# A decoder layer on one core: the step order written out as a string, and the layer norm's last operation on ScalarE

**Profile.** One profiled execution on the slowest core, in us unless ns is written; L12 is line 12 of the kernel. 1 busy time (PEld: TensorE's weight loads), 2 busy tenths in 40 slices (PEclk: granted clock), 3 DMA queues, 4 the chain that ended last, 5 costly groups with the idle time before them and its releaser, 6 DMA issues.

```text
span 330.3 us, 6395 instructions
## 1 busy us (share of the span) xinstructions
PE 272.4 (82%) x2445; PEld 127.8 (39%) x2458; DVE 237.7 (72%) x522; ACT 167.7 (51%) x220; POOL 136.5 (41%) x203
## 2 busy tenths in 40 slices
PE   6799788887988978997978997996987777991891
PEld 2396343332533443432533362443424323350540
DVE  6489878976889799758996838396447943553476
ACT  4471576679838667689368879103551045110000
POOL 7174373335634454105132335537214280068033
PEclk9799999999999999999999999799679997597596
DMA  3834251001501251003000010100003001000000
GB/s 85 225 100 109 70 152 35 3 4 48 142 8 33 67 144 49 8 2 95 7 4 0 3 52 0 50 0 6 32 0 98 0 5 34 1 0 17 15 1 32
DMA packets 19918, 14.32 MB, mean 43 GB/s; under 512 B 2704, under 2 KB 19888, under 8 KB 19888
## 3 DMA queue, kind: packets, MB, share of 16 engines
q1 hardware_dynamic: 19584, 13.66, 15.4%
q10 hardware_dynamic: 304, 0.26, 0.3%
HBM read 2.58 MB, written 1.05 MB: 11 GB/s over the span
## 4 chain that ended last, share of the span: by engine, by line
PE 43%; DVE 31%; ACT 9%; POOL 8%; issue 5%; DMA 2%; SPq 1%; ACTq 1%; DVEq 0%; POOLq 0%
PE banks L1297 9%; DVE peaks L986 6%; PE banks L1130 5%; DVE xpeaks L1000 5%; POOL yw L784 5%; PE banks L1317 4%; ACT probs L884 4%; PE banks L1122 4%; DVE peaks L994 4%; PE banks L1118 4%; PE banks L1347 3%; DVE normed L961 3%; PE banks L1279 3%; PE banks L1229 3%; DVE yw L1091 2%
## 5 line engine op out<-in xcount | busy, mean ns | idle before, releaser
L986 DVE TENSOR_REDUCE peaks<-banks 128x2 f32<-128x768 f32 (+3 forms) x77 | 83.1, 1120 | 18.1 <-PE banks L1234 17.8
L884 ACT ACTIVATE probs<-banks 128x1024 f32<-128x1024 f32 x80 | 79.7, 1026 | 27.0 <-PE banks L1279 24.7
L773 POOL TENSOR_SCALAR_AFFINE_SELECT probs<-probs 128x512 f32<-128x512 f32 (+1 forms) x80 | 43.9, 548 | 78.0 <-ACT probs L884 77.8
L784 POOL TENSOR_TENSOR yw<-yw 128x512 f32<-128x512 f32 (+2 forms) x42 | 34.5, 821 | 49.2 <-DVE yw L1091 30.6
L1297 PE MATMUL banks<-probs,v_s 128*18 128x256 f32 (+3 forms) x512 | 43.3, 444 | 0.7 <-POOL probs L773 0.5
L891 ACT ACTIVATE xprobs<-banks 77x1024 f32<-77x1024 f32 x32 | 31.2, 1017 | 16.3 <-PE banks L1307 16.0
L1347 PE MATMUL banks<-expert_w_s,normed_t 128*128 128x512 f32 x64 | 34.5, 657 | 5.2 <-DVE yw L1091 4.1
L1279 PE MATMUL banks<-q_stack,k_stack 64*128 64x512 bf16 (+3 forms) x256 | 30.4, 301 | 7.0 <-ACT probs L884 3.1
L1229 PE MATMUL banks<-causal_slot,pick_slot 64*128 64x128 bf16 (+2 forms) x308 | 25.5, 243 | 6.6 <-ACT probs L884 2.8
L1234 PE MATMUL banks<-k_stack,q_stack 62*128 62x128 bf16 (+3 forms) x224 | 27.7, 296 | 0.0
L1091 DVE TENSOR_TENSOR yw<-banks,g_comb 128x512 f32<-128x512 f32 x32 | 21.0, 685 | 7.1 <-PE banks L1347 4.3
(11 more groups left out here) (161 smaller groups left out, 409.0 us busy)
## 6 DMA issues: line engine op xcount, KB each, us to landing
q_stack<-parts_q SPq DMA_DIRECT2D x24, 128.0 KB, 2.4
k_stack<-parts_k SPq DMA_DIRECT2D x24, 128.0 KB, 2.4
xq_stack<-parts_x SPq DMA_DIRECT2D x24, 128.0 KB, 2.4
state<-in_x SPq DMA_DIRECT2D x4, 256.0 KB, 5.0
out<-state SPq DMA_DIRECT2D x4, 256.0 KB, 2.3
expert_w_s<-in_expert_w SPq DMA_DIRECT2D x1, 512.0 KB, 4.4
xk_stack<-parts_x SPq DMA_DIRECT2D x6, 77.0 KB
q_stack<-peaks_t ACTq DMA_DIRECT2D x16, 8.0 KB
```

The lines of the kernel that those rows point to most:

```text
L773: gp.affine_select(out=v, in_=v, compare_op=ALU.is_ge, fill=0.0, base=0, pattern=pattern, channel_multiplier=-1).then_inc(causal_done, 1)
L784: link(gp.tensor_tensor(y[:, 0:n], y[:, 0:n], y[:, n:2 * n], ALU.add))
L884: ac.activation(probs[:, grp % 2, 2 * u:2 * u + 2, :], both_banks(step), ACT.Exp, scale=SCALE).then_inc(taken_of(step), 1)
L986: ve.tensor_reduce(peaks[:, f, t, heads[0]:heads[0] + n].rearrange("p a s -> p s a"), both_banks(step)[:, :, 0:n * width].rearrange("p s ( ...
```

**Old kernel.**

| | before |
|---|---|
| time, median of 2 runs | 330.68 us |
| profiled execution: its own time, its span | 332.64 us, 330.3 us |
| PE busy | 272.4 us (82%) |
| DVE busy | 237.7 us (72%) |
| ACT busy | 167.7 us (51%) |
| POOL busy | 136.5 us (41%) |
| normed on DVE, L961 x48 | 16.5 us, mean 445 ns |
| rstd on POOL, L733 x12 | 12.6 us, mean 1047 ns |
| warm matmuls in the planned steps, L1150 x65 | 20.8 us, mean 427 ns |
| mean granted TensorE clock | 0.93 |
| chain that ended last, by engine | PE 43%, DVE 31%, ACT 9%, POOL 8%, issue 5% |

**Computes.**

```python
def _layernorm(x, axis=-1, eps=1e-05):
    m = jnp.mean(x, axis=axis, keepdims=True)
    v = jnp.var(x, axis=axis, keepdims=True)
    return (x - m) / jnp.sqrt(v + eps)

x = x + _L0_attn_ref(_layernorm(x, axis=-1), L0_attn_Wq, ..., L0_attn_bp)
x = x + _L0_xattn_ref(_layernorm(x, axis=-1), ctx_1024, ctx_1024, mask_Bx1x1xS2_bk0, ...)
x = x + _L0_ffn_ref(_layernorm(x, axis=-1), L0_ffn_gate_W, ..., L0_ffn_expert_b)
```

**Change tried.** The planner goes away. `ORDER` is now a string with one letter per step: each letter names one of eleven chains and takes the next step from it, and a digit inserts that many warm matmuls. The chains are finer than before: the peaks of the cross-attention, its scores, the experts' matmuls and the summing of the experts are chains of their own. The norm behind the cross-attention, the gate and the choice of experts now stand in the chain of the cross-attention ("c"), and the sums in another ("u"). A bank is the one released longest ago in the order of the list, where the planner went by modelled times. The end of the string, from the last cross-attention on, reads in the order: `add_attention`, one "u", `ln_stats`, `ln_norm`, two experts, warm, two experts, `turn_x`, `gate`, warm, `choose`, warm, and then two "u" that are sums.

The layer norm is computed as x * rstd + shift with shift = -mean * rstd: VectorE has one more small operation (`lowered`), GpSimd one more behind the power (`shift`), and ScalarE does the four 128 x 128 operations in place of VectorE.

```diff
-ORDER = ('scores', 'experts', 'cross', 'scale', 'peaks', 'prepare', 'attend', 'context')
+ORDER = ("52nn7nnnnnnnnnpppppppppnppppppp2pppppppp3np4nppppnppnspspsspsspsnpnpssaassappnppnpaapaaspspspsppnspaspmspsassap"
+         "xpaxpaapassnmpnppmnpspspsnpaspmsssapaapmpspapppamasmpsppsmpsnspxmsmspapxsxssanpallnallaaxapsmsxlslmlnspplpnpnpn"
+         "paypsmysapnycspyaspscpsmyapmpppyaaapmcspycpympscpmsmpcssappssalslcplcascsalscnllsaalapsmlpcppascspcyymasycymm"
+         "saycspyemppyccmypumppcpmassepeeuulaslscslaclsscueaslasllascsemlecseaacyaaacymucymcyymmucyuyccuymucmcmcemeceeuc"
+         "clll4lllleueleecyyccyuu2cyuy3c2yycuecyucecececuecuccee12eecc543c32uu2euueu2eeuueeeeuuu")
...
 def chains():
...
-    c = {name: [] for name in ORDER}
+    c = {letter: [] for letter in "npsamlyceux"}
...
-        c["scale"] += [("turn_mix", b, 0), ("add_attention", b, 0)] + norm(b, 1)
-        c["scale"] += [("project_xq", b, 0), ("split_xq", b, 0)] + [("xpeak", b, u) for u in range(len(XPEAKS))]
-        c["scale"] += [("split_xpeaks", b, 0), ("turn_xpeaks", b, 0)]
...
+        c["m"] += [("mix", b, 0), ("mix", b, 1), ("turn_mix", b, 0), ("add_attention", b, 0)] + norm(b, 1)
+        c["m"] += [("project_xq", b, 0), ("split_xq", b, 0)]
+        c["l"] += [("xpeak", b, u) for u in range(len(XPEAKS))] + [("split_xpeaks", b, 0), ("turn_xpeaks", b, 0)]
+        c["y"] += [("xscores", b, n) for n in range(PAIRS)]
...
-        c["cross"] += [("turn_mix", b, 1), ("add_attention", b, 1)]
-        c["experts"] += norm(b, 2) + [("gate", b, 0), ("choose", b, 0)] + [("expert", b, u) for u in range(3)]
-        c["experts"] += [("turn_gate", b, 0), ("expert_bias", b, 0), ("sum_experts", b, 0)]
-        for u in range(3, 2 * T):
-            c["experts"] += [("expert", b, u)] + [("sum_experts", b, u // 2)] * (u % 2)
-        c["experts"] += [("store", b, 0)]
...
+            c["c"] += [("xvalues", b, g)] + [("xmix", b, g // 2)] * (g % 2)
+        c["c"] += [("turn_mix", b, 1), ("add_attention", b, 1)] + norm(b, 2) + [("gate", b, 0), ("choose", b, 0)]
+        c["e"] += [("expert", b, u) for u in range(2 * T)]
+        c["u"] += [("turn_gate", b, 0), ("expert_bias", b, 0)] + [("sum_experts", b, t) for t in range(T)] + [("store", b, 0)]
...
 def plan():
...
+    def oldest(width):
+
+        return min(range(BANKS + 1 - width), key=lambda i: (max(released[i:i + width]), i))
+
+    for n, letter in enumerate(ORDER):
+        if letter.isdigit():
+            step = "warm", n, int(letter)
+            place[step] = oldest(1)
+            before[step] = (last[place[step]],)
+            steps.append(step)
+            continue
+        step = next(left[letter])
...
 # GpSimd, ln_stats
-                    gp.tensor_tensor(rstd[:, n], var[:, n], minus_half[:], ALU.pow).then_inc(rstd_ready, 1)
+                    link(gp.tensor_tensor(rstd[:, n], var[:, n], minus_half[:], ALU.pow))
+                    gp.tensor_tensor(shift[:, n], lowered[:, n], rstd[:, n], ALU.mult).then_inc(rstd_ready, 1)
 # ScalarE
+                elif kind == "ln_norm":
+                    n = 3 * b + k
+                    i = NORM[step]
+                    act.wait_ge(rstd_ready, STATS[("ln_stats", b, k)])
+                    if i > 2:
+                        wait_full(act, ("turn_x", *NORMS[i - 3][1:]))
+                    for t in range(T):
+                        last = ac.activation(normed[:, i % 2, t], state[:, b, t], ACT.Identity, bias=shift[:, n, t:t + 1],
+                                             scale=rstd[:, n, t:t + 1])
+                    last.then_inc(norm_ready, 1)
 # VectorE, ln_stats
-                    ve.tensor_scalar(var[:, n], moments[:, n, :, 1], LN_EPS, None, ALU.add).then_inc(var_ready, 1)
+                    ve.tensor_scalar(var[:, n], moments[:, n, :, 1], LN_EPS, None, ALU.add)
+                    ve.tensor_scalar(lowered[:, n], moments[:, n, :, 0], -1.0, None, ALU.mult).then_inc(var_ready, 1)
                 elif kind == "ln_norm":
                     n = 3 * b + k
-                    i = NORM[step]
-                    dve.wait_ge(rstd_ready, STATS[("ln_stats", b, k)])
-                    if i > 2:
-                        wait_full(dve, ("turn_x", *NORMS[i - 3][1:]))
-                    for t in range(T):
-                        last = ve.tensor_scalar(normed[:, i % 2, t], state[:, b, t], moments[:, n, t, 0:1],
-                                                rstd[:, n, t:t + 1], ALU.subtract, ALU.mult)
-                    last.then_inc(norm_ready, 1)
```

More of the change, by code:

```diff
@@ L93, in cost @@
[L93 to L113, removed]
@@ L129, in norm @@
         return [("ln_stats", b, n), ("ln_norm", b, n), ("turn_x", b, n)]
-    c = {name: [] for name in ORDER}
+    c = {letter: [] for letter in "npsamlyceux"}
     for b in range(B):
-        c["prepare"] += norm(b, 0)
+        c["n"] += norm(b, 0)
         if (b, 0) in TILED_PEAKS:
[L135 to L139, removed]
+            c["n"] += [("project_kt", b, 0), ("project_qt", b, 0)]
+        c["n"] += [("project_q", b, 0), ("project_k", b, 0), ("split_q", b, 0), ("split_k", b, 0), ("project_v", b, 0)]
@@ L140, in chains @@
         for f in range(2):
             if (b, f) in TILED_PEAKS:
-                c["peaks"] += [("tile_peak", b, (2 * f + g, i, j)) for g in range(2) for i in range(len(TILE_PEAKS))
-                               for j in range(4)]
-            else:
-                c["peaks"] += [("peak", b, (f, u)) for u in range(len(PEAKS))]
-            c["peaks"] += [("split_peaks", b, f), ("turn_peaks", b, f)]
+                c["p"] += [("tile_peak", b, (2 * f + g, i, j)) for g in range(2) for i in range(len(TILE_PEAKS))
+                           for j in range(4)]
+            else:
+                c["p"] += [("peak", b, (f, u)) for u in range(len(PEAKS))]
@@ L147, in chains @@
+            c["p"] += [("split_peaks", b, f), ("turn_peaks", b, f)]
         for g in range(GROUPS):
-            c["scores"] += [("scores", b, (g, u)) for u in range(SCORE_PAIRS)]
-            c["attend"] += [("values", b, (g, v)) for v in range(len(VALUES))]
-            c["attend"] += [("take_mix", b, g // 2), ("mix", b, g // 2)] * (g % 2)
-        c["scale"] += [("turn_mix", b, 0), ("add_attention", b, 0)] + norm(b, 1)
-        c["scale"] += [("project_xq", b, 0), ("split_xq", b, 0)] + [("xpeak", b, u) for u in range(len(XPEAKS))]
@@ L160, in chains @@
-        c["experts"] += [("turn_gate", b, 0), ("expert_bias", b, 0), ("sum_experts", b, 0)]
-        for u in range(3, 2 * T):
-            c["experts"] += [("expert", b, u)] + [("sum_experts", b, u // 2)] * (u % 2)
-        c["experts"] += [("store", b, 0)]
+            c["s"] += [("scores", b, (g, u)) for u in range(SCORE_PAIRS)]
+            c["a"] += [("values", b, (g, v)) for v in range(len(VALUES))] + [("take_mix", b, g // 2)] * (g % 2)
+        c["m"] += [("mix", b, 0), ("mix", b, 1), ("turn_mix", b, 0), ("add_attention", b, 0)] + norm(b, 1)
@@ L164, in chains @@
+        c["u"] += [("turn_gate", b, 0), ("expert_bias", b, 0)] + [("sum_experts", b, t) for t in range(T)] + [("store", b, 0)]
+    c["x"] += [("context_keys", 0, 0), ("split_context", 0, 0)] + [("context_values", n, 0) for n in range(B)]
     return c
@@ L227 @@
-STACKS = {"split_q": ("q", 3, 2, 1), "split_k": ("k", 3, 2, 1), "split_xq": ("x", 3, 2, 1), "split_context": ("x", 3, 2, 1)}
-def remaining(chains):
-    follow, length = {}, {}
-    for steps in chains.values():
-        for n, step in enumerate(steps):
-            for x in needs(step):
-                if x[0] == "stacked":
-                    x = ({"q": "split_q", "k": "split_k", "x": "split_xq"}[x[2]], x[1], 0) if x[1] >= 0 else ("split_context", 0, 0)
-                elif x[0] == "queries":
-                    x = ("project_qt", x[1], 0)
-                follow.setdefault(x, []).append(step)
-            if n + 1 < len(steps) and steps[n + 1][1] == step[1]:
-                follow.setdefault(step, []).append(steps[n + 1])
-    def measure(step):
-        if step not in length:
-            pe, work = cost(step)
-            length[step] = pe + sum(busy + lag for _, busy, lag in work) + (6.0 if step[0] in STACKS else 0.0) + max(
-                (measure(x) for x in follow.get(step, ())), default=0.0)
-        return length[step]
-    for steps in chains.values():
-        for step in reversed(steps):
-            measure(step)
-    return length
@@ L257, in plan @@
-def plan():
-    left = {name: list(steps) for name, steps in chains().items()}
-    free = dict.fromkeys(("act", "dve", "pool", "dma"), 0.0)
-    tiles, issue, mode = [0.0] * 4, 3.0, None
-    bank_free, bank_uses, fulls = [0.0] * BANKS, [(i, 0) for i in range(BANKS)], [0] * BANKS
-    takes = [0] * BANKS
-    for i in CAUSAL_BANKS:
-        bank_free[i] = 8.0
-    done, begun, place, steps, norms, turned = {}, {}, {}, [], [], set()
-    before, full, taken = {}, {}, {}
-    ahead = {kind: [] for kind in AHEAD}
```

(178 more changed lines are left out.)

79 lines of the change are left out of this document (4 added, 75 removed).

**Outcome.** The changed kernel takes 291.2 us (median of 11 runs, 287.96 to 300.8), beside 329.99 us for the kernel before (10 runs, 326.4 to 333.68): a ratio of 0.881, with a 95% interval of 0.875 to 0.886.

The account below looks back on a forecast made before the run. The prediction took TensorE and VectorE as sharing the bound up to about 207 us, latency and order after it. Its terms summed as 330.7 - 9 - 4 - 5 - 3 + 6 = 316 us, range 306 to 327.

Parts of the forecast that it names:

- the price of moving the norm: All twelve norms moved from VectorE to ScalarE: minus 5 us for work taken off VectorE, plus 6 us for longer norms.
- VectorE's relief: Whole kernel: taking 16.5 us of work off VectorE, 31% of the chain that ended last, saves 5 us.
- the longer norm: Norms on ScalarE: each grows by about 1 us, half of the twelve lie on the path, adding 6 us.
- The three terms for the order: Step order: minus 9 us at the last norm, minus 4 at the previous sequence's norm, minus 3 through the middle.
- What bounds the kernel: Whole kernel: TensorE and VectorE share the bound to about 207 us; latency and order bound the last 42 us.
- The last norm's queue: Kernel's end: putting the last norm ahead of the experts and sums it queued behind saves 9 us.
- The same term for the sequence before: Norm of the sequence before, at 267 to 273 us: same shape with other work beside it, saving 4 us.
- A rebalanced middle: Middle of the kernel: a rebalanced order of steps saves 3 us.
- The strongest way to the other side: Middle: norms queued among ScalarE's exponentials delay scores, losing 15 us, giving 336 us; chance of over 2% slower 0.05.

**Why the prediction was right on the side and far off in size.**

The main cause: the new order and the norm's move to ScalarE pay together. The written-out order with the norm left on VectorE took 313.7 us, 16.4 less than before; moving the norm to ScalarE in that order took off another 22.5 us, to 291.2. In the planner's order the same move cost some 23 us (353.3 by the median, the four runs scatter by 11). In us, medians:

| | norm on VectorE | norm on ScalarE |
|---|---|---|
| planner's order and banks | 330 | 353.3 |
| new order and banks | 313.7 | 291.2 |

What makes the move pay is the room behind a norm. Every engine takes its work in one fixed order, and a norm passes through VectorE, GpSimd, then ScalarE or VectorE, and then TensorE. The planner's list has one to five other steps between a norm and its transposes, in eleven cases of twelve; the new one has five to 17 in eight of them. With that room the norm can be done by ScalarE, where standing 24.6 us until GpSimd has the shift costs little, and leaves VectorE, where work and waiting cost some 20 us. With nothing moved but nine of the twelve transposes, up in the new list by 1 to 17 steps, the kernel took 331.3 us, as slow as before the change (330.6), instead of 291.2; TensorE's idle time until ScalarE had the norm grew from 3.5 us in 4 waits to 33.7 us in 10. This shows that the gain needs the room, and not that the gain is this wait: against the kernel before, where it was 13.9 us, the wait is 10.4 us shorter, of 24.4 us less idle time of TensorE.

The step that failed is the price of moving the norm, minus 5 for VectorE's relief and plus 6 for the longer norm, together plus 1 us in whatever order. In the new order it measured minus 22.5. The three terms for the order, minus 9, 4 and 3, make minus 16, and the order with the norm on VectorE measured minus 16.4. So nearly the whole miss, 23.5 of 24 us, lies in the two terms of the norm. That the three for the order come out so close is partly luck, as only the first was tried alone.

Point by point:

- What bounds the kernel. I said that TensorE and VectorE share the bound up to about 207 us, and that latency and order bound the rest. The first half fits what VectorE's time cost, but a nearly full TensorE (36.61 of 41 us from 83 to 124 us) had more left to win than the sum allowed. It went to 38.37 there, and from 36.16 to 40.24 of 42 us from 165 to 207 us. Over the whole span TensorE's idle time fell from 57.9 to 33.5 us, 24 of the 35 us that separate the two profiled spans, about half of it up to 207 us.
- The last norm's queue, minus 9 us: right in mechanism and size. Before, 10.8 us passed between the end of the addition and the power on GpSimd, behind weightings of experts and three sums. In the changed kernel it is 2.6 us. With only this norm put back behind the last two experts and sums, the kernel took 300.9 us, 9.7 more. The same term for the sequence before, minus 4, was not tried alone; the traces show the same shortening (16.8 to 3.4 us).
- A rebalanced middle, minus 3: not tried alone. What the order is worth depends on where the norm is done: 16.4 us in all with the norm on VectorE (330.1 to 313.7), and 70 us with it on ScalarE and the banks chosen by the same rule (361.1 to 291.2). The sum had one value for both. The list of waits of the kernel before, 13.9 us of TensorE's idle time in 6 waits before the norms' transposes, would not have shown it: 9.6 us of these are the last two norms, which I had priced.

```profile
274.50 0.66 PE L1130 MATMUL banks<-ident,normed 128*128 128x128 f32 x4 [1.86 <-DVE normed L961]
...
306.25 1.11 PE L1130 MATMUL banks<-ident,normed 128*128 128x128 f32 x4 [7.73 <-DVE normed L961]
```

- Taking the norm off VectorE, minus 5: mis-sized in the new order, where VectorE's time is worth some 20 us. With VectorE repeating the norm's operations into a tile that nobody reads, the changed kernel took 303.0 us, 11.8 more, for 18.3 us of work. With VectorE also waiting for GpSimd's power, 12.6 us in 8 waits, it took 311.4, another 8.4. I counted the busy time by VectorE's share of the chain and left the wait out: an engine that takes its queue in order is held by work and wait together. In the list of waits of before it stood as 11.3 us for four norms.
- A norm longer by 1 us, half of them on the path, plus 6: mis-sized both ways. In the new order TensorE waits 3.5 us for norms done by ScalarE and 5.7 us for norms done by VectorE, so the delay costs next to nothing. In the planner's order the two terms should have come to plus 1 as well; they came to some plus 23. There TensorE waited 22.6 us in 9 waits for ScalarE's norm, where VectorE's had cost 13.9; that is 8.7 us of the 20.2 between the profiled spans, and 7.2 are TensorE's own longer busy time at a granted clock of 0.91 against 0.93.
- The strongest way to the other side was that norms queued among the exponentials delay TensorE by 15 us in the middle, 336 us. In the new order this did not happen. In the planner's order the kernel did get slower, but only half of TensorE's 22.6 us are waits behind earlier work of ScalarE (10.8 us in 6 waits); in the other half ScalarE itself had to wait for GpSimd. With the transposes moved close in the new order, ScalarE began the norm within 0.8 us of GpSimd's last operation in all ten waits: the way over three engines was what TensorE waited for, and hardly a queue of exponentials.

A ScalarE operation of 128 x 128 with scale and bias from pointers has a median of 479 ns, where I had estimated 400; four take 1.65 us. The Trainium skill, "ScalarE: Activation LUTs", section "What ACT_TABLE_LOAD costs", gives 186 ns plus 0.833 ns per column, some 93 ns for each pointer operand, and an overlap of some 93 ns between neighbours. An estimate from that page is 479 ns for one and 1.64 us for four. The trace agrees.

The Trainium skill, "Perfetto Trace Analysis", section "Tensor Engine Instruction (MATMUL, LD_WEIGHTS)", says that ScalarE, VectorE and GpSimd take their queues strictly in order. The traces agree: with the norm on VectorE in the new order, VectorE stood for 4.58 us until the power was there, 19 row maxima ran only behind the norm, and TensorE waited 4.03 us for a bank that they had to empty.

The choice of banks brings nothing in the planner's order: with the norm on ScalarE it took 353.3 us with its own banks and 361.1 us with the new rule. Not tried: the new order with the planner's banks, and the new places of the warm matmuls by themselves. The 40 us of the moved transposes divide, as far as the profiled executions show it, into 30 us of TensorE's idle time, all of it the longer wait for the norm, and 6 us of its busy time at a lower mean granted clock (0.911 against 0.942); the rest is the distance of the profiled executions from the medians. How much of the new order's gain comes from starting the first sequences' cross-attention and experts earlier wasn't isolated.

**What to carry to other kernels.**

Where engines run through fixed queues, place a step by the latency of what it reads, not only by its turn: a producer that hops over three engines wants several independent steps between it and its consumer, and a nearly full engine wants no wait for another engine in its queue. Before moving work to an idler engine, look at what stands ahead of it in that queue and at how soon the consumer comes; the same edit cost some 23 us in one order and brought 22.5 us in another. Don't price such an edit apart from the order in which it will run. To price relief of an engine, count the time that it stands waiting for others for that work, too, and not its busy time alone.

**What the runs showed of the hardware.**

The ScalarE operation of 128 x 128 with two pointer operands is slower than VectorE's for the same data by the medians, 479 ns against 341 ns, and it was still worth moving there. The totals are closer, since some of VectorE's took far longer (up to 2.08 us): 19.7 us for the 48 on ScalarE, and on VectorE 16.5 us in the kernel before and 19.5 us in the new order. The power on GpSimd for 128 x 4 values takes 1.01 us, and the product of two such tiles behind it 0.20 us, so the added shift was the small part of the norm's delay.
